# Overflow table cut into eight groups, transposes of full height, and a longer run of filler matmuls, in an attention and expert kernel

### What is the reference?

```python
x = x + _L0_gnn_ref(_layernorm(x), x2, v, adj)          # 8 heads of 32, masked softmax
# _L0_ffn_ref, on xf = _layernorm(x), 2048 x 256:
logits = xf @ Wg + bg
w, idx = jax.lax.top_k(logits, 2)
w = softmax(w, axis=1)
combine = einsum('tk,tke->te', w, one_hot(idx, 16))
for e in range(16):
    h = gelu(xf @ W1[e] + b1[e], approximate=False)     # 256 -> 1024
    y = h @ W2[e] + b2[e]                               # 1024 -> 256
    out = out + combine[:, e:e + 1] * y
```

### Which lines change?

`find_extras` is cut into eight functions with the same instructions in the same order; one is called after the first hidden chunk of each of the blocks 2 to 9. The x transposes always take 128 rows of the tile, so the third piece of a row tile is cleared once, by GpSimd, before the first rows are loaded, and SyncE waits for that. `keep_warm` runs 13 rounds of 8 filler matmuls and not 8.

```diff
@@ GpSimd, end of the attention
         last_scatter(NT - 2)
+        experts.clear_rows(pool)
         last_rows_of(NT - 1)
         last_scatter(NT - 1)
@@ expert_stage
+    def clear_rows(pool):
+        pool.wait_ge(pv_done, 2 * NT)
+        nc.gpsimd.memset(x_in[:, :, Q - 1, :], 0.0).then_inc(rows_clear, 1)
@@ sync
         sp.wait_ge(pv_done, 2 * NT)
+        sp.wait_ge(rows_clear, 1)
         sp.wait_ge(scattered, 16 * TOPK * NT)
@@ vector, loop over blocks s and chunks c
-                if c == 3 and s == 0:
-                    find_extras()
+                if c == 0 and s == 2:
+                    rooms_of_experts()
+                if c == 0 and s == 3:
+                    room_steps()
...
+                if c == 0 and s == 9:
+                    rows_of_extras()
@@ tensor, transpose_rows
-                for q, (at, rows) in enumerate(pieces(s if isinstance(s, int) else E)):
-                    last = nc.tensor.transpose(xt_ps[k][:, at:at + rows], x_in[0:rows, i, q, k * P:k * P + P],
-                                               ident2[0:rows, 0:rows])
+                for q, (at, _) in enumerate(pieces(s if isinstance(s, int) else E)):
+                    last = nc.tensor.transpose(xt_ps[k][:, at:at + P], x_in[:, i, q, k * P:k * P + P], ident2[:, :])
@@ tensor
-        keep_warm(8)
+        keep_warm(13)
```

More of the change, by code:

```diff
@@ L1042, in attention_stage @@
     return Programs(sync, gpsimd, scalar, vector, tensor)
-FirstSteps = namedtuple("FirstSteps", "load_biases load_weights split_up_high split_up_low order_consts")
+FirstSteps = namedtuple("FirstSteps", "load_biases load_weights split_up_high split_up_low order_consts clear_rows")
 def expert_stage(nc, ctx, shared, x1, w1, b1, w2, b2, slots_x, block_rows, region):
@@ L1159, in expert_stage @@
     order_step, order_consts, turns_ready = sem("order_step"), sem("order_consts"), sem("turns_ready")
+    rows_clear = sem("rows_clear")
     step, table_ready, pool_waited = sem("step"), sem("table_ready"), sem("pool_waited2")
@@ L1464, in order_experts, with rooms_of_experts @@
             nc.vector.tensor_copy(turn_i[:, :], turn_fp[:, :]).then_inc(turns_ready, 1)
-        def find_extras():
+        def rooms_of_experts():
             dve.wait_ge(const_ready, 1)
@@ L1473, in find_extras, with room_steps @@
             nc.vector.memset(room[:, 0:FIXED], float(B))
+        def room_steps():
             do(red(out=room[:, FIXED:E], in_=chosen[:, :, :], axis=AX.X, op=ALU.add))
@@ L1477, in find_extras, with count_extras @@
             do(tt(starts[:, :, :], starts[:, :, :], room[:, :].unsqueeze(2).to_broadcast([1, E, MOST]), ALU.add))
+        def count_extras():
             do(nc.vector.tensor_copy(region_end_i[:, :], ahead[0:1, :]))
@@ L1480, in find_extras, with order_extras @@
             do(tt(over[:, :, :], count_e[:, :].unsqueeze(2).to_broadcast([1, E, MOST]), starts[:, :, :], ALU.is_gt))
+        def order_extras():
             do(red(out=extra_e[:, :], in_=over[:, :, :], axis=AX.X, op=ALU.add))
@@ L1483, in find_extras, with experts_of_extras @@
             do(red(out=end_e[:, :], in_=tri_n[:, :, :], axis=AX.X, op=ALU.add))
+        def experts_of_extras():
             do(tt(ended[:, :, :], end_e[:, :].unsqueeze(1).to_broadcast([1, EXTRAS, E]), nth[:, :, :], ALU.is_le))
@@ L1486, in find_extras, with rooms_of_extras @@
             do(tt(ended_n[:, :, :], ended[:, :, :], room_step[:, :].unsqueeze(1).to_broadcast([1, EXTRAS, E]), ALU.mult))
+        def rooms_of_extras():
             do(red(out=room_fp[:, :], in_=ended_n[:, :, :], axis=AX.X, op=ALU.add))
@@ L1489, in find_extras, with turns_of_extras @@
             do(tt(ended_n[:, :, :], ended[:, :, :], extra_e[:, :].unsqueeze(1).to_broadcast([1, EXTRAS, E]), ALU.mult))
+        def turns_of_extras():
             do(red(out=before_fp[:, :], in_=ended_n[:, :, :], axis=AX.X, op=ALU.add))
@@ L1493, in find_extras, with rows_of_extras @@
             do(ts(before_fp[:, :], before_fp[:, :], 0.0, float(MOST - 1), ALU.max, ALU.min))
+        def rows_of_extras():
             do(ts(before_fp[:, :], before_fp[:, :], float(B), None, ALU.mult))
@@ L1532, in vector @@
                     down_low(s, s % 2, c - 1)
-                if c == 3 and s == 0:
-                    find_extras()
+                if c == 0 and s == 2:
+                    rooms_of_experts()
+                if c == 0 and s == 3:
+                    room_steps()
+                if c == 0 and s == 4:
+                    count_extras()
+                if c == 0 and s == 5:
+                    order_extras()
+                if c == 0 and s == 6:
+                    experts_of_extras()
+                if c == 0 and s == 7:
+                    rooms_of_extras()
+                if c == 0 and s == 8:
+                    turns_of_extras()
+                if c == 0 and s == 9:
+                    rows_of_extras()
                 if c in (3, 5) and s < E - 1:
@@ L1634, in tensor @@
         extras(pe, extra)
-    return FirstSteps(load_biases, load_weights, split_up_high, split_up_low, order_consts_made), Programs(sync, gpsimd, scalar, vector, tensor)
+    return FirstSteps(load_biases, load_weights, split_up_high, split_up_low, order_consts_made, clear_rows), Programs(sync, gpsimd, scalar, vector, tensor)
 def layer(nc, x, adj, x2, v, wg, bg, w1, b1, w2, b2, out):
```

### What does the profiler show before the change?

How to read it: one execution, slowest core, us unless ns; L and a number is a source line. 1 busy time by engine, 2 the same in 40 slices (tenths; PEclk the granted TensorE clock), 3 DMA queues, 4 the chain that set the end, 5 groups by cost and what they waited for, 6 DMA issues and landing times. The chain is left out here.

```text
span 851.9 us, 24434 instructions
## 1 busy us (share of the span) xinstructions
PE 791.9 (93%) x8846; PEld 690.6 (81%) x8846; DVE 673.8 (79%) x1488; ACT 657.7 (77%) x1047; POOL 304.3 (36%) x673
## 2 busy tenths in 40 slices
PE   5799999999999999999999999975499999999992
PEld 4578888888888888888888888864499999999992
DVE  6888888888888888888888888864877677787870
ACT  5499998998899899899989889951366676768751
POOL 6211225335334244344254252233005334354342
PEclk9899999999999999999999999997799999999997
DMA  9921202112012022022021020063245566677621
GB/s 292 274 61 28 45 2 58 36 24 57 27 34 57 21 39 58 14 47 58 3 57 41 20 57 27 2 229 120 58 160 139 145 185 182 175 201 234 180 43 21
DMA packets 54645, 74.76 MB, mean 88 GB/s; under 512 B 4732, under 2 KB 47356, under 8 KB 54524
## 3 DMA queue, kind: packets, MB, share of 16 engines
q1 hardware_dynamic: 45372, 56.34, 20.9%
q0 software_dynamic: 9152, 16.85, 12.0%
HBM read 65.68 MB, written 16.37 MB: 96 GB/s over the span
## 5 line engine op out<-in xcount | busy, mean ns | idle before, releaser
L907 PE MATMUL ps<-ident,scores 128*128 128x128 f32 x2048 | 275.6, 278 | 2.8 <-DVE probsT L820 1.4
L907 PEld LDWEIGHTS ps<-ident,scores 128*128 128x128 f32 x2048 | 227.0, 141 | 53.5 <-ACT probsT L498 20.4
L498 ACT COPY probsT<-ps 128x512 f32<-128x512 f32 x384 | 212.4, 588 | 59.5 <-PE ps L907 59.5
L472 ACT ACTIVATE scores<-scores,row_min 128x2048 f32<-128x2048 f32 x127 | 256.1, 2017 | 1.6 <-DVE row_min L705 1.6
L705 DVE CUSTOM_DVE_ANT_0 scores<-ps,mask,row_min 128x1024 f32<-128x1024 f32 x128 | 164.3, 1284 | 31.3 <-DVE row_min L683 20.8
L683 DVE CUSTOM_DVE_ANT_0 scores<-ps,mask 128x1024 f32<-128x1024 f32 x128 | 156.5, 1223 | 35.8 <-PE ps L890 32.9
L890 PE MATMUL ps<-keysT,queriesT 96*128 96x512 f32 x512 | 156.0, 422 | 5.7 <-issue 2.4
L926 PE MATMUL ps<-probsT,values 128*32 128x128 f32 x4096 | 137.9, 276 | 0.8 <-DVE outT L827 0.8
L1339 POOL DMA_INDIRECT out<-y_sb,ids x43 | 77.9, 1811 | 136.0 <-ACT y_sb L1399 123.2
L926 PEld LDWEIGHTS ps<-probsT,values 128*32 128x32 f32 x4096 | 104.2, 109 | 21.8 <-issue 21.8
L1382 ACT ACTIVATE hid<-ps,b1T 128x256 f32<-128x256 f32 (+8 forms) x128 | 64.2, 502 | 53.7 <-PE ps L1575 37.1
(11 more groups left out here) (226 smaller groups left out, 1072.0 us busy)
## 6 DMA issues: line engine op xcount, KB each, us to landing
w_raw<-in_L_ffn_W SPq DMA_DIRECT2D x32, 1024.0 KB, 6.9
mask<-in_adj POOLq DMA_DIRECT2D x16, 512.0 KB, 6.3
slots_x<-probsT SPq DMA_DIRECT2D x16, 260.0 KB, 7.3
x_in_sb<-slots_x SPq DMA_DIRECT2D x16, 260.0 KB, 2.9
scores<-in_L_gnn_x SPq DMA_DIRECT2D x4, 512.0 KB, 7.7
x_q<-in_x SPq DMA_DIRECT2D x16, 128.0 KB, 2.2
probsT<-in_x SPq DMA_DIRECT2D x1, 2048.0 KB, 14.6
values<-in_L_gnn_v SPq DMA_DIRECT2D x1, 2048.0 KB, 18.5
```

The costliest lines, as they stand in the source:

```text
L472: nc.scalar.activation(buf, buf, ACT.Exp, bias=row_min[:, 1, g % 4:g % 4 + 1], scale=-1.0, accum_out=row_sum[:, bass.ds(t * H + g, 1)]).th ...
L498: nc.scalar.copy(probsT[:, g, BPG * grp:BPG * grp + BPG, :], t_ps[grp % 2][:, :].rearrange("p (c n) -> p c n", n=P)).then_inc(act_ev, 1)
L907: last = nc.tensor.transpose(t_ps[grp % 2][:, i * P:i * P + P], scores[:, h % SM, m:m + P], ident[:, :])
```

### How long did it take before?

| what | value |
|---|---|
| time, median of 3 runs | 853.19 us (852.85 to 854.11) |
| the profiled execution's own time | 853.65 us |
| its span in the profile | 851.9 us |
| busy share of the span: PE, DVE, ACT, POOL | 93%, 79%, 77%, 36% |
| 603.2 to 610.7 us (7.5 us): PE busy, DVE busy | 1.49 us, 6.62 us |
| 610.7 to 615.4 us (4.7 us): PE busy, DVE busy, granted TensorE clock | 0.04 us, 4.63 us, 0.50 |
| 647 to 663 us (16 us): PE busy, DVE busy, granted TensorE clock | 16.00 us, 11.78 us, 1.00 |
| wait of `up` (L1575) for VectorE's low part of the weights (L1248), after 615 us or ending there | 10.7 us, once |

### Faster or slower?

Faster: a run takes 1.5% less time than it did.

The kernel with the change takes 839.93 us (median of four runs, 839.55 to 841.64), against 853.12 us for the kernel before: a ratio of 0.9847 with a 95% interval of 0.983 to 0.9864, or 13.2 us less. The profiled execution has a span of 838.1 us, against 851.9.

What follows compares the result with a forecast made beforehand. The prediction took VectorE to set the time at the start of the experts and TensorE from block 1 on. Its terms summed to 14.6 us, so 853.2 less 14.6 gave 838.6 us, between 834.5 and 843.5.

Steps and rivals of the forecast that it cites:

- the table: VectorE at the start of the experts: taking it out of block 0 brings everything behind it forward by 7.9 us.
- The eight groups: Blocks where VectorE is busy 11.8 of 16 us: pieces of about 1 us each, expected not to show.
- the way to a slower kernel that the prediction priced at 858 us: Blocks 8 and 9: each group stalls TensorE, each stall costs 1.5 us more; 858 us; slower by over 0.2%: chance 0.03.
- The clock at block 1: First twelve matmuls of block 1: 3.46 us against 1.76 later; with a wait of some 2 us, 1.7 us back.
- More filler ahead of the experts: Before block 0: five more rounds end near 590, ahead of the rows; faster transposes and first chunks, some 1.5 us survive.
- Full transposes: x transposes in the blocks: short third pieces cost 18 idles, 3.0 us; taller ones give about 3.5 us with matmuls behind.
- The clearing of the third pieces: On GpSimd before the first rows load: it falls into a wait; no cost counted.
- the four terms: Gains summed over the kernel: table 7.9, clock at block 1 1.7, filler 1.5, full transposes 3.5 us; 14.6 us together.

### Why the sum held although one of its steps failed

The main cause of the gain is the table that was taken out of block 0. It stood in VectorE's queue ahead of the low part of block 1's weights, and TensorE had nothing else to do. With the table alone put back into block 0 the kernel took 847.66 us, 7.7 of the 13.2 us that the change brought, and TensorE's wait for those weights was 10.7 us again where it is 2.82 without. The prediction put this term at 7.9 us, the length of the table in the trace. That the length was the gain could be read from the profile before: those weights, whose end ended TensorE's wait, stood right behind the table in VectorE's queue, VectorE was busy for 4.63 of the 4.7 us from the table to that end, and table and weights both lay on the chain of work that ended last.

**The eight groups that the table was cut into would not show in blocks 2 to 9.** Right, and the runs pin it down: from block 1's 25th matmul to the last one the kernel takes 211.39 us with the groups in blocks 2 to 9 and 211.37 with the table back in block 0. VectorE had room there (11.8 of 16 us busy in the kernel before), and what it makes in one block is used a block later; in the changed kernel TensorE waited for nothing from 615 to 815 us. So the way to a slower kernel that the prediction priced at 858 us, a stall and a fallen clock for each group, did not open at all.

**The clock at block 1 would come back and give 1.7 us.** This is the step that failed, with its sign. Before the change the clock had fallen in TensorE's wait of 10.7 us ahead of block 1, the hole. The prediction took a hole of about 2 us for short enough to keep the clock at full. In the changed kernel's profile (an execution of 839.87 us, close to the median) the hole was 2.82 us, the granted clock fell from 2.4 to 1.2 GHz (1.00 to 0.50) 2.1 us into it, and it stayed down until 610.7 us, 6.1 us into block 1. The first 24 matmuls took 6.53 us; before the change, after a hole of 10.7 us, they took 5.22. So the term was not -1.7 but +1.3 us, 3.0 us off; with the clock held it would have been about -1.4 (5.22 to 3.80). With filler matmuls in the hole, and nothing else changed, the 24 matmuls took 3.80 us and the kernel 837.96 us, 2.0 us less than the changed kernel. A shorter hole need not be a smaller loss: what counts is whether the clock falls in it, and when it comes back afterwards, and both varied. With the short transposes put back alone a hole of the same 2.8 us did not bring the clock down, and the 24 matmuls took 3.80 us; with only the filler put back to eight rounds the clock held to the end of the hole, was at half as block 1 began, and was back after 3.4 us and not 6.1, and they took 5.31 us. What decides between these is not shown. The Trainium skill, "TensorE: Matmul & The Clock Gate" (Part 1: The HAM clock gate), says that the chip observes TensorE's activity by a rhythm of its own that does not start with the kernel, so that the moment of a change differs from run to run; three different outcomes of one hole agree with that.

**More filler ahead of the experts would give 1.5 us.** The mechanism was right in the profile. With the clock held, the first transposes and the way to block 0's first matmul took 2.07 us and not 2.95 (0.88 less), and block 0 itself, beside the table, was 0.95 us shorter (8.81 less the table's 7.86): 1.8 us. Not all of that is the filler: with 8 rounds and not 13, and the full transposes kept, these stretches were 1.42 us longer. The other 0.4 us came with the rest of the change, 0.27 of them between the first transpose and block 0's first matmul (2.95 us with short pieces, 2.68 with full ones, both with 8 rounds). As a gain in time the filler can't be told from nothing: with 8 rounds the kernel took 840.55 us, 0.6 us more, in an interval that nearly coincides with the changed kernel's. There the clock that came back sooner at block 1 gave back 1.22 of the 1.42 us, while the rows landed 1.05 us later. Nor do thirteen rounds always hold: of four profiles with them two kept the clock through block 0's first chunk. With the short transposes put back it fell during the first transposes, after 1.6 us without work, and with the table put back just behind them, after 1.1 us without work ahead of them.

**Full transposes would give 3.5 us.** Right in kind and a little small: 4.36 us in the stretch from block 1's 25th matmul to the last (215.75 to 211.39 us), and 4.35 us in the same stretch when the short pieces alone were put back. The kernel then took 843.87 us, 3.9 us more, but in that time the clock's moves ahead of block 1 and in it have a part too. The idles of 0.17 us ahead of each short piece, 18 of them in 3.0 us, were what the profile names. Beside them the transposes and the six matmuls behind them went from 0.99 + 1.07 to 0.66 + 0.89 us in block 1, 0.51 us in a block of which there were nine. The taller piece costs nothing that can be seen: a piece of 64 rows, with the idle ahead of it and the delay behind it, was dearer than one of 128. The Trainium skill, "TensorEngine Tiling (Array Packing)" (Key Properties), has it that a change of tiling mode drains TensorE; the idle ahead of each short piece, gone when all have 128 rows, agrees, though no run here shows that a short piece counts as another mode.

The sum was 14.6 us, the measured gain 13.2; 839.93 us lies inside the range of 834.5 to 843.5. That the sum came so close is in part luck. Of the terms the table was exact, the clock at block 1 was 3.0 us too good, and what came out better than its term made up 2.25 us of that in the profile, whose gain is 13.8 us: the transposes by 0.9, the way from the first transpose to block 1, beside the table, by 0.3, the rows, which landed 0.61 us sooner after the filler's start, and the filler itself, which began 0.44 us sooner. The last two belong to no term. The rows came 8.73 to 8.89 us after the filler's start in the four profiles with thirteen rounds and after 9.34 and 9.78 in the two with eight; whether the rounds or chance made the difference stays open. The clearing of the third pieces, put at nothing, took 0.55 us on GpSimd, which then waited 3.29 us for VectorE.

### What carries over to other kernels?

Small serial work on an engine that stands at a hand-over between stages can cost its full length there (7.9 us here), and can be free where another engine sets the time: look for a block where that engine has room and its results are used a block later, and cut the work so that each piece fits. A hole on TensorE that gets shorter may lose the clock all the same; after closing a wait, read the granted clock behind it, and if a hole is left, try filling it with matmuls (with 48 small ones here the matmuls behind it took 2.7 us less in the profile, and the kernel 2.0 us less). Transposes of fewer rows between full ones cost time ahead of them and behind them here, 0.51 us a block; padding them to full height, with the rest cleared once, can be cheaper than saving the columns.

### What did the hardware show that was not expected?

The clock fell in a hole of 2.82 us and then stayed at half through 6.1 us of unbroken matmuls, nearly twice the 3.2 us after a hole of 10.7 us in the kernel before. The first filler matmuls show the same spread: 104 of them took 8.57 us in the changed kernel, where the clock rose at about 586.8 us, 5.5 us into them (0.50 in each microsecond up to 586, 0.58 in the next, then 1.00), and 7.24 us with the short transposes put back; before the change it rose at about 584.4 us, 2.7 us into them (0.78 in the microsecond from 584, then 1.00). Between these profiles the same filler differs by 1.3 us and the first 24 matmuls of block 1 by 2.7 us (3.80 to 6.53), each as the clock went. A gain that hangs on when the clock changes is uncertain by about that much here, which is as large as two of the four terms (1.7 and 1.5 us).
